# Two chained attention layers on one core: batch 0's stacks loaded ahead of the late weights, and a schedule of its own for the last batch

## The diff under test

At the start, SyncE issues the 12 copies of the first half of batch 0's stacks (`load_first`, in four groups as the parts of q and k get ready) and the mask row ahead of the four late weight matrices and four biases. TensorE's wait for the late weights moves from the head of the second pass to batch 0's "v" job; VectorE's own wait for them, ahead of its loop, stays. LEAD goes from 23 to 22, some steps of every batch move by one to four blocks, and the stack copies are dealt to other blocks.

At the end, the last batch takes its blocks from a second table, AT_LAST. In the passes after the last batch (b >= BATCHES), the jobs that used `spare` take the three ring buffers in turn, "o2" is done in one piece, the square root is split into two steps, and the last result is stored in two halves.

```diff
-LEAD = 23
+LEAD = 22
 
 AT = {
     ("k", 0): -39, ("k", 1): -30, ("q", 0): -27, ("q", 1): -25, ("shift", 0): -4, ("shift", 1): 8, ("v", 0): -7,
     ("v", 1): -6, ("k2", 0): 25, ("v2", 0): 33, ("v2", 1): 34, ("q2", 0): 40, ("s2", 0): 42, ("s2", 1): 43,
     ("s2", 2): 44, ("s2", 3): 45, ("t2", 0): 48, ("t2", 1): 50, ("o2", 0): 50, ("o2", 1): 53, "load q": -29,
-    "load k": -49, "load v": -10, "load x": 20, "load mask": 20, "load ctx 1": 16, "mask": 24, "x sums 0": 25,
-    "x sums 1": 28, "mean^2": 33, "sqrt": 36, "scale 0": 47, "result": 56, "v^2": -5, "mask x 0": 23,
-    "mask x 1": 24, "invert": 25, "stats": 29, "mean": 32, "ex2": 33, "var": 34, "x scale": 37, "x shift": 38,
-    "x mask": 39, "scale 1": 46, "load shift 0": -4, "load shift 1": 8, "gather dens": 23, "gather mean": 25,
-    "gather ex2": 24, "store inv": 25, "load inv": 29,
+    "load k": -50, "load v": -10, "load x": 20, "load mask": 16, "load ctx 1": 17, "mask": 23, "x sums 0": 24,
+    "x sums 1": 29, "mean^2": 33, "sqrt x": 36, "sqrt": 36, "scale 0": 46, "result": 55, "v^2": -6, "mask x 0": 22,
+    "mask x 1": 27, "invert": 26, "stats": 29, "mean": 32, "ex2": 33, "var": 36, "x scale": 37, "x shift": 38,
+    "x mask": 39, "scale 1": 46, "load shift 0": -2, "load shift 1": 6, "gather dens": 23, "gather mean": 25,
+    "gather ex2": 25, "store inv": 25, "load inv": 27,
 }
 
-STACK_LOADS = {0: {-30: 2, -29: 1, -27: 1, -26: 1, -25: 1, -24: 2, -23: 2, -22: 1, -20: 1},
-               1: {-22: 2, -21: 1, -20: 3, -16: 1, -15: 1, -14: 1, -12: 1, -10: 1, -9: 1}}
+AT_LAST = {
+    ("k2", 0): 25, ("v2", 0): 34, ("v2", 1): 35, ("q2", 0): 42, ("s2", 0): 42, ("s2", 1): 43, ("s2", 2): 44,
+    ("s2", 3): 45, ("t2", 0): 48, ("t2", 1): 49, ("o2", 0): 50, ("o2", 1): 53, "mask": 24, "x sums 0": 27,
+    "x sums 1": 28, "mean^2": 33, "sqrt": 35, "scale 0": 47, "result": 56, "mask x 0": 19, "mask x 1": 24,
+    "invert": 26, "stats": 27, "mean": 28, "ex2": 33, "var": 34, "x scale": 37, "x shift": 37, "x mask": 39,
+    "scale 1": 49, "gather dens": 23, "gather mean": 28, "gather ex2": 24, "store inv": 25, "load inv": 29,
+    "sqrt x": 33,
+}
+
+STACK_LOADS = {0: {-36: 1, -30: 2, -28: 1, -27: 2, -26: 1, -24: 1, -23: 2, -22: 2},
+               1: {-24: 1, -22: 2, -21: 1, -20: 2, -18: 1, -14: 1, -12: 2, -11: 1, -10: 1}}
...
+def when(event, d):
+
+    return AT_LAST[event] if d == BATCHES - 1 and event in AT_LAST else AT[event]
+
+
+def due(b, t, event):
+
+    for d in (b - AT[event] // BLOCKS, BATCHES - 1):
+        if exists(d) and divmod(when(event, d), BLOCKS) == (b - d, t):
+            return d
+    return None
...
+def block_jobs(b, m):
+
+    if b >= BATCHES:
+        return [("t2", due(b, m, ("t2", n)), n) for n in range(2) if due(b, m, ("t2", n)) is not None]
+    return [(kind, b + off, n) for kind, off, n in BLOCK_JOBS[m] if exists(b + off)]
+
+
+def fillers(b, m):
+
+    jobs = [(kind, due(b, m, (kind, n)), n) for kind, n in JOBS_BESIDE if due(b, m, (kind, n)) is not None]
+    return [job for job in jobs if job not in START]
+
+
+def rests(b, m):
+
+    if b >= BATCHES or m not in O2_REST or not exists(b + O2_REST[m][0]):
+        return []
+    return [(b + O2_REST[m][0], O2_REST[m][1])]
+
+
+def shifts(b, m):
+
+    return [("shift", due(b, m, ("shift", n)), n) for n in range(2) if due(b, m, ("shift", n)) is not None]
...
+SEQUENCE, SPARE_SEQUENCE = list(START), []
+for _b in range(FIRST, LAST + 1):
+    for _m in range(BLOCKS):
+        SEQUENCE += block_jobs(_b, _m) + (fillers(_b, _m) if _b >= BATCHES else []) + shifts(_b, _m)
+        SPARE_SEQUENCE += fillers(_b, _m) if _b < BATCHES else []
...
+        def home(b, kind, d, n):
+            return slot(kind, d, n)[:, 0, :] if b >= BATCHES else spare
...
+            def load_part(d, p, half, n, a, j):
+                stack, part = (q_stack, k_stack)[n][p], (Q_PARTS, K_PARTS)[n][j]
+                sp.wait_ge(*(rest_made if part else part1)[n].after(d, a + 1))
+                row, ch = STRIP * a + D * j, P // 2 * half
+                sp.dma_start(stack[row:row + D, 4 * half:4 * half + 4, :].bitcast(fp32),
+                             splits[n][ch:ch + P // 2, a, part, :].bitcast(fp32)).then_inc(stack_in[n][half].sem, 16)
+
+            def load_mask_rows(d, p, half):
+                for row in (ROW_MASK, STRIP + ROW_MASK):
+                    sp.dma_start(k_stack[p][row:row + 1, 4 * half:4 * half + 4, :].bitcast(fp32),
+                                 maskrow_dram[d:d + 1, :].unsqueeze(1).to_broadcast([1, HALF // 2, T]))\
+                        .then_inc(maskrow_in[half].sem, 16)
+
+            def load_first(n, part):
+
+                for a in range(2):
+                    for j in range(len(Q_PARTS)):
+                        if (Q_PARTS, K_PARTS)[n][j] == part:
+                            load_part(0, 0, 0, n, a, j)
+
+            sp.wait_ge(consts, CONSTS[0])
+            sp.sem_inc(turns, 1)
+            sp.wait_ge(ones_made, ONES[0])
+            load_first(1, 0)
+            sp.wait_ge(mask_scaled, 1)
+            sp.dma_start(maskrow_dram, mask_f).then_inc(maskrow_out, 16)
+            load_first(1, 1)
+            load_first(0, 0)
+            sp.wait_ge(maskrow_out, 16)
+            load_mask_rows(0, 0, 0)
+            load_first(0, 1)
             for dst, src in ((wv_sb, wvT), (w1v_sb, w1vT), (w1q_sb, w1qT), (w1k_sb, w1kT)):
                 sp.dma_start(dst[:, :, :], src.rearrange("(c p) o -> p c o", p=P)).then_inc(weights_in, 16)
...
             for dst, src in ((b1q_sb, b1q), (b1k_sb, b1k), (bv_sb, bv), (b1v_sb, b1v)):
                 sp.dma_start(dst[:, :], src).then_inc(weights_in, 16)
-            sp.wait_ge(mask_scaled, 1)
-            sp.dma_start(maskrow_dram, mask_f).then_inc(maskrow_out, 16)
...
+                            if d is not None and (d, half) != (0, 0):
+                                load_stack(d, d % 2, half, loaded, count)
...
+            def out2(dst, d, n, blocks):
                 for mb in blocks:
-                    last = nc.tensor.matmul(spare[:, :], values2[:, mb, n * P:n * P + P], probs2T[:, mb, :],
+                    last = nc.tensor.matmul(dst[:, :], values2[:, mb, n * P:n * P + P], probs2T[:, mb, :],
                                             start=(mb == 0), stop=(mb == KB - 1))
                 return last
...
+            def filler(b, kind, d, n):
+                dst = claim(kind, d, n)[:, 0, :] if b >= BATCHES else claim_spare(kind, d, n)
                 if kind in "qk":
...
+                    if d == 0:
+                        pe.wait_ge(weights_in, WEIGHTS)
+                        pe.sem_inc(turns, 1)
...
+                    last = out2(dst, d, n, range(KB) if b >= BATCHES else range(2))
+                    if b < BATCHES:
+                        return
                 last.then_inc(made[kind].sem, 1)
...
             def body(b, p):
                 if b == FIRST + 1:
-                    pe.wait_ge(weights_in, WEIGHTS)
-                    pe.sem_inc(turns, 1)
                     pe.wait_ge(consts, VALUES_READY)
                     pe.sem_inc(turns, 1)
                     pe.wait_ge(ones_made, 1)
...
                         nc.scalar.activation(spread[:, :], stats[:, 10:12], ACT.Sqrt).then_inc(spread_done.sem, 1)
+                    d = due(b, t, "sqrt")
+                    if d is not None:
                         act.wait_ge(*var_clamped.after(d, 1))
                         nc.scalar.activation(ex2[:, :, :], ex2[:, :, :], ACT.Sqrt).then_inc(std_done.sem, 1)
...
-            act.wait_ge(*result_out.after(B, 0))
+            for half in range(CH):
+                act.wait_ge(*result_made.after(BATCHES - 1, half + 1))
+                act.dma_start(out[BATCHES - 1, half * P:half * P + P, :], x1[:, half, :]).then_inc(result_out.sem, 16)
+            act.wait_ge(*result_out.after(BATCHES, 16))
...
+            def add_result(d, n, ps):
+                dve.wait_ge(*made["o2"].after(d, n + 1))
+                nc.vector.scalar_tensor_tensor(out=x1[:, n, :], in0=ps[:, :], scalar=b1v_sb[:, n:n + 1],
+                                               in1=x1[:, n, :], op0=ALU.add, op1=ALU.add)\
+                    .then_inc(result_made.sem, 1)
...
+                        elif kind == "o2" and b >= BATCHES:
+                            add_result(d, n, ps)
+                    for d, n in rests(b, t):
+                        add_result(d, n, spare)
```

More of the change, by code:

```diff
@@ L49 @@
 assert all(sum(_by.values()) == 4 * len(Q_PARTS) for _by in STACK_LOADS.values())
-assert all(AT[_e] >= AT["gather dens"] for _e in ("gather mean", "gather ex2"))
-assert all(AT[f"{_e} 0"] <= AT[f"{_e} 1"] for _e in ("mask x", "x sums"))
+assert all(_t[_e] >= _t["gather dens"] for _t in (AT, AT_LAST) for _e in ("gather mean", "gather ex2"))
+assert all(_t[f"{_e} 0"] <= _t[f"{_e} 1"] for _t in (AT, AT_LAST) for _e in ("mask x", "x sums"))
+assert all(_t[_e] < _t[_e[0], _e[1] + 1] for _t in (AT, AT_LAST) for _e in _t
```

(124 more changed lines are left out.)

148 lines of the change are left out of this document (64 added, 84 removed).

## What the kernel has to compute

```python
# layer 1: 16 heads, d = 16
q, k, v = Wq @ x + bq, Wk @ ctx + bk, Wv @ ctx + bv      # per batch, then split into heads
attn = softmax(where(mask, q.T @ k / sqrt(d), -inf))
mean, ex2 = attn @ v, attn @ (v * v)
std = sqrt(relu(ex2 - mean * mean))
x1 = (masked_instance_norm(x) * std + mean) * mask
# layer 2: one head of 32 channels
q2, k2, v2 = W1q @ x1 + b1q, W1k @ ctx + b1k, W1v @ ctx + b1v
out = v2 @ softmax(q2.T @ k2).T + x1
```

## The kernel as it stood

| what | value |
|---|---|
| median of 3 executions | 1420.68 us (1418.14 to 1425.22) |
| profiled execution: its own time / its span | 1423.32 us / 1421.3 us |
| TensorE (PE) busy | 1336.8 us, 94% |
| VectorE (DVE) busy | 910.9 us, 64% |
| ScalarE (ACT) busy | 916.6 us, 64% |
| GpSimd (POOL) busy | 167.2 us, 12% |
| mean granted TensorE clock | 0.97 |
| PE busy by fortieths of the span, in tenths | 4899899899999999999999999999999999999965 |
| granted clock by fortieths, in tenths | 8689999999999999999999999999999999999986 |
| chain that ended last, shares | PE 73%, DMA 9%, SPq 6%, ACT 5%, DVE 4%, issue 4% |

### One profiled run, no edit

How to read it: one execution, slowest core, us unless ns; L and a number is a source line. 1 busy time by engine, 2 the same in 40 slices (tenths; PEclk the granted TensorE clock), 3 DMA queues, 4 the chain that set the end, 5 groups by cost and what they waited for, 6 DMA issues and landing times.

```text
span 1421.3 us, 16796 instructions
## 1 busy us (share of the span) xinstructions
PE 1336.8 (94%) x5600; PEld 513.5 (36%) x5600; DVE 910.9 (64%) x1062; ACT 916.6 (64%) x1298; POOL 167.2 (12%) x124
## 2 busy tenths in 40 slices
PE   4899899999999999999999999999999999999965
PEld 1323233433334343333434333333433333343322
DVE  4864666767766676776667677666767766676241
ACT  1256667676666767666676766667676666767742
POOL 5101111010111101011110101111110101000000
PEclk8689999999999999999999999999999999999986
DMA  8444535453444645354454534445453543622120
GB/s 149 93 88 116 114 98 124 124 102 102 120 96 113 127 120 105 99 124 91 113 123 124 105 100 121 95 115 128 117 110 95 126 90 103 127 75 80 46 85 15
DMA packets 95253, 149.21 MB, mean 105 GB/s; under 512 B 19872, under 2 KB 25008, under 8 KB 95168
## 3 DMA queue, kind: packets, MB, share of 16 engines
q1 hardware_dynamic: 66752, 96.76, 31.3%
q10 hardware_dynamic: 28416, 51.39, 12.3%
HBM read 70.46 MB, written 26.25 MB: 68 GB/s over the span
## 4 chain that ended last, share of the span: by engine, by line
PE 73%; DMA 9%; SPq 6%; ACT 5%; DVE 4%; issue 4%; ACTq 0%; DVEq 0%
PE att L540 26%; PE spare L425 10%; PE spare L452 9%; PE spare L446 9%; PE ring L527 9%; PE ring L512 8%; DMA k_stack<-split_k 7%; SPq L299 3%; ACT probs L589 2%; DVE row_max L882 2%; PE spare L488 1%; PE ring L463 1%; DVE stats L965 1%; SPq L342 1%; DMA q_stack<-split_q 1%
## 5 line engine op out<-in xcount | busy, mean ns | idle before, releaser
L882 DVE TENSOR_REDUCE row_max<-ring 128x2 f32<-128x1024 f32 x512 | 611.0, 1221 | 294.6 <-PE ring L527 289.9
L589 ACT ACTIVATE probs<-ring 128x1024 f32<-128x1024 f32 x512 | 506.0, 1022 | 140.6 <-PE ring L512 139.3
L540 PE MATMUL att<-probs,values 128*33 128x512 f32 x2048 | 507.6, 606 | 0.5
L527 PE MATMUL ring<-k_stack,q_stack 49*128 49x512 f32 x1024 | 232.3, 452 | 19.4 <-DMA q_stack<-split_q 9.5
L512 PE MATMUL ring<-q_stack,k_stack 51*128 51x512 f32 x1024 | 227.4, 442 | 7.9 <-DVE row_max L882 3.3
L540 PEld LDWEIGHTS att<-probs,values 128*33 128x33 f32 x2048 | 93.0, 110 | 233.1 <-issue 225.9
L527 PEld LDWEIGHTS ring<-k_stack,q_stack 49*128 49x128 f32 x1024 | 98.3, 189 | 134.1 <-issue 71.5
L512 PEld LDWEIGHTS ring<-q_stack,k_stack 51*128 51x128 f32 x1024 | 96.8, 186 | 132.1 <-issue 61.2
L452 PE MATMUL spare<-probs2T,values 128*128 128x512 f32 x256 | 127.2, 622 | 17.1 <-issue 15.4
L782 POOL TENSOR_TENSOR split_k<-split_k 128x512 fp32r<-128x512 f32 x32 | 40.6, 1270 | 618.9 <-ACT split_k L676 618.9
L674 ACT ACTIVATE split_q<-spare,bq_sb 128x512 fp32r<-128x512 f32 x30 | 20.6, 688 | 100.2 <-PE spare L425 100.2
(11 more groups left out here) (78 smaller groups left out, 995.1 us busy)
## 6 DMA issues: line engine op xcount, KB each, us to landing
k_stack<-split_k SPq DMA_DIRECT2D x192, 128.0 KB, 4.3
q_stack<-split_q SPq DMA_DIRECT2D x192, 128.0 KB, 3.6
moments_dram<-raw SPq DMA_DIRECT2D x256, 66.0 KB
xs<-x_dram ACTq DMA_DIRECT2D x32, 512.0 KB, 4.0
ctx_v<-ctx_dram ACTq DMA_DIRECT2D x32, 512.0 KB, 4.3
ctx_k<-ctx_dram ACTq DMA_DIRECT2D x16, 512.0 KB, 5.4
ex<-moments_dram SPq DMA_DIRECT2D x32, 256.0 KB
mean<-moments_dram SPq DMA_DIRECT2D x32, 256.0 KB
```

Source lines behind the costliest of these rows:

```text
L527: last = nc.tensor.matmul(ps[:, a, :], q_stack[o][rows, h, qb * P:qb * P + P], k_stack[o][rows, h, :], start=True, stop=True)
L540: last = nc.tensor.matmul(att[STRIP * a:STRIP * a + COLS, :], values[p][:, kb, HALF * a + h, :], probs[h % 2][:, kb, a, :], start=(kb == 0 ...
L589: nc.scalar.activation(probs[h % 2][:, kb, :, :], slot("st", b, t), ACT.Exp, scale=SCALE).then_inc(exp_done.sem, 1)
L882: nc.vector.reduce_max(row_max[:, t // 16, :, t % 16], slot("mx", d, t), axis=AX.X).then_inc(max_done.sem, 2)
```

## A guess before measuring

TensorE was taken to bound the kernel between the first and last 40 us, so only the two ends would gain: 5 + 5 + 4 + 1 = 15 us, giving 1406 us, range 1399 to 1414.

## Timing with the edit

Change in run time: -2.7%.

The kernel takes 1381.75 us (median of 4; 1380.89 to 1385.79) against 1420.79 us, a ratio of 0.9728 (95% interval 0.9697 to 0.9759): 39 us less, where 15 had been forecast. The profiled execution spans 1379.2 us against 1421.3 us.

A forecast was written before the change was run, and what follows sets the result against it.

The forecast's parts named there:

- the change leaves that work as it is: Between the first and last 40 us: TensorE is busy in all but a few waits, its work unchanged by the diff.
- TensorE's wait of 15.4 us ahead of the layer-2 output: Steady batches: an existing wait, at most 1.1 us once per batch, 15.4 us in all; used to size the possible loss.
- The start: Batch 0's first half, where TensorE waited 9.5 us for the last q copy: a gain of 5 us, not 9.5.
- VectorE's first maximum: Start of the kernel: it came at 35.44 us before and was estimated near 30.5 us, a gain of 5 us.
- the late weights and three copies of the second half out of the way of the last q copy: Start: that copy, issued at 24.67 us before, should be issued near 21 us and land several us earlier.
- VectorE would wait for the weights: Start: the late weights now land after the stacks and VectorE still waits for them, limiting the gain to 5 us.
- The end: Last batch: x1 ready sooner, layer-2 scores without waits, and outputs with a halved store; 5 + 4 + 1 us.
- x1 of the last batch: End: with roots split and ordered first and batch 14's outputs in separate buffers, ready 4 to 6 us sooner.
- the gap between the clamp of the variance and its root: End: clamp ended at 1377.6 us, but two value copies and a table load held the root until 1381.1 us.
- the four layer-2 scores with their exponentials: End: scores follow one another without waiting for the previous exponential, 4 times 1.6 us less ScalarE's need, about 4 us.
- the outputs and the store: End: the second output no longer waits for the first's addition and the store is halved, about 1 us.
- The rival: Steady batches: shifted blocks and shorter lead add about 1 us wait in each of 14 or so; 1421 us (within 0.5%: 0.12).

## Afterwards

### Why the prediction was wrong

The forecast was 1406 us (1399 to 1414): 15 us less, 5 at the start and 10 at the end, with the batches between unchanged. The kernel took 1381.75 us, 39 us less. The direction was right; the size failed in one step.

**The failed step: "the change leaves that work as it is", said of the stretch between the ends.** The forecast put the gain there at nothing; it was 24.2 of the 42.1 us between the two profiles. The main cause is when, and behind what, the last copies of the split k into the stacks (the k copies) are issued. Before, the last four stack copies of a batch's second half, three of them k copies, were issued behind a 0.5 MB gather. In one batch read from the trace they took 9.0, 5.6, 8.4 and 9.0 us from issue to landing, the eight issued ahead of it 3.4 to 4.4 us. ScalarE, which splits the next batch's k into the buffer that the k copies read, stood 2.7 us per batch for them (32.6 us in 12 batches); in that batch, the last 1.5 us of the wait came after the projection that it splits had ended. Behind that split in its stream stood the copy of the transposed layer-2 probabilities, and TensorE, whose next job needs that copy, stood 1.1 us per batch. After the change the k copies are issued earlier and ahead of the gather; in the steady batches nothing waits on them, and a batch takes 81.3 us, not 82.8 us. From batch 1 to batch 15 the kernel became 17.9 us shorter, and TensorE's idle time there fell by 15.0 us.

The runs show it from both sides. With only the new deal of the copies over the blocks and the later gather put into the kernel before, it took 1397.52 us, ratio 0.9855 (0.9808 to 0.9903), and gained 14.9 us between batch 1 and batch 15. With these two taken out of the kernel after, and all else kept, it took 1405.52 us, 24 us more, of which 17.85 us lie between batch 1 and batch 15, and both waits were back. With the gather's move alone undone it took 1379.84 us, with the deal alone undone 1378.67 us: each alone gives slack enough. The order alone is not the cause, then: with the gather's move undone it stood ahead of two k copies, which landed after 4.4 and 6.5 us, before the projection even began; with both undone it stood ahead of four copies again, and the last landed after 9.6 us.

The landing times of the stack copies in the same 25 us of a batch, first before, then after (the figures are minimum, median and maximum):

```profile
DMA to landing us min/median/max: 3.4/4.2/9.0
```

```profile
DMA to landing us min/median/max: 3.4/4.7/6.4
```

The median is no lower after; the longest is. Of the k copies alone the slowest took 9.0 us before and 5.2 us after, and ScalarE waits for the last of them. The Trainium skill ("DMA: Bandwidth & Descriptors", section "Two DMAs through the same engine are not ordered") says that descriptors in one queue of a DMA engine start in order and are pipelined. The landing times of the kernel before agree, 5.6 to 9.0 us behind the gather and 3.4 to 4.4 us ahead of it; when a descriptor starts, no run here shows.

**What could have been read beforehand.** The forecast listed TensorE's wait of 15.4 us ahead of the layer-2 output and then took it as fixed, and used it only to size a possible loss. It ended in "issue", which names no releaser. The next question, what ScalarE waited for, was not asked. Its waits over the whole span, before, have this one:

```profile
ACT split_k L674 <- DMA k_stack<-split_k: 57.0, 14, 20.4
```

One piece of 20.4 us lies in the first 40 us and stays after the change; the other 13, 36.6 us in all, do not. The chain on the page of the profile gives 7% of the span to that DMA alone. The diff moves those copies and that gather. A wait named in the chain, on a transfer that the diff moves, is a term of the sum and not a rival's price.

**Batch 1.** The largest single piece of the wait was there: ScalarE waited 4.0 us on the k copies and TensorE 2.55 us. But most of what batch 1 gained goes with TensorE's clock. The two stretches that end with its second small transpose of the row maxima became 6.6 us shorter: TensorE's busy time fell by 4.5 us (69.6 to 65.1) and its idle time by 2.1 us, with a granted clock of 0.90 and 0.96 before and of 1.00 in both after. The forecast took TensorE as busy and unchanged after the first 40 us; before, its mean granted clock was 0.92 over the 106 us from batch 0's first such transpose to batch 1's second. Whether the shorter waits raised the clock is not shown: the kernel with both halves of the copies' move undone had 0.95 and 0.96 in those two stretches, one profile each.

**The start: size nearly right, reason in part wrong.** 5 us had been forecast at VectorE's first maximum, from the late weights and three copies of the second half out of the way of the last q copy. That maximum came at 31.74 us, 3.7 us earlier (30.5 us forecast); the first small transpose of the row maxima, by which the start is measured here, came 6.5 us earlier. Most of the other 2.8 us, which the forecast did not have, is one pair of maxima fewer ahead of it (1.1 us; with the lead back at 23 the pair is back) and one value projection of batch 0 that took 3.78 us at a granted clock of 0.50 (1.2 GHz) before and 1.96 us at 1.00 (2.4 GHz) after: that the gain at that transpose comes near the 5 us is partly luck. The weights' place was not the reason: with them issued first again in the kernel after (and the last batch's table undone), the first transpose came at 53.73 us, against 54.68 us with them behind. With the copies newly dealt in the kernel before, and the weights left in front, one copy of the second half instead of three stood ahead of the last q copy; the first maximum came at 32.58 us, 2.9 us earlier than before, and the first transpose at 56.24 us, 4.9 us earlier, with that projection at the full clock too. So the second half's copies are the part of the reason that held. That VectorE would wait for the weights was right: the last late bias released its first maximum. That wait gave back what the weights' place could have gained: TensorE's first scores began at 27.41 us with the weights behind and at 29.75 us with them in front.

**The end: right.** 10 us forecast, 11.4 us measured. Counted from the last small transpose, x1 of the last batch was ready 4.9 us sooner (4 to 6 forecast); the gap between the clamp of the variance and its root, 3.5 us before, was gone. The rest became 6.5 us shorter (5 forecast): the four layer-2 scores with their exponentials by 4.8 us (4 forecast), the outputs and the store by 1.5 us (1 forecast). With the last batch's table undone (and the late weights first again), the time from the last transpose to the end rose from 96.9 to 99.7 us, against 108.3 us before (the four other kernels with the last batch's table took 93.7 to 97.1 us), so most of this gain hangs on what that run kept, such as the ring and the split root; these were not taken apart.

**The rival**, a new wait of about 1 us per batch, did not come; the old one went. The lead and the moved compute steps, undone by themselves, cost 4.8 us (1386.52 us), so they too helped, by about 0.3 us per batch, which the forecast had at zero.

### What to carry to other kernels

When an engine's wait ends in "issue" or at another engine, follow it one engine further, to what that engine waited for; a DMA that is nobody's visible bottleneck may hold a buffer that a second engine wants to overwrite, and the second engine's stream holds the third. When a diff moves copies or gathers in a queue, list which buffer each one frees and who waits for that. Where two edits each suffice, undoing one alone shows nothing: undo both, and do both alone. And take a gain apart into idle and busy time: of the 6.6 us in batch 1, 4.5 us were busy time of TensorE at a higher granted clock, which no list of waits shows.

### What was not expected of the hardware

The same 128 KB copies landed in 3.4 to 4.4 us when issued ahead of a 0.5 MB gather and in 5.6 to 9.0 us when issued behind it; the medians of the two kernels (4.2 us with the gather ahead of the last four, 4.7 us without) hide it. Two copies behind the same gather, in the kernel after with the gather alone put back, took 4.4 and 6.5 us, so the gather's place does not fix the landing time by itself. And the granted clock moved where TensorE's own stream had not been edited: one value projection near the start took 3.63 us at a granted clock of 0.54 in the kernel after with both halves of the copies' move undone, and 1.96 us at 1.00 in the kernel after, one profile each.
